# Normalised rows made by ScalarE instead of VectorE, and mixing straight from PSUM, in two stages of a four-layer kernel

**Trace summary.** The page is one execution under the profiler, slowest core; times in us unless marked ns, Lnnn a source line. Parts: engine busy times, 40 slices in busy tenths (PEclk is TensorE's granted clock), DMA queues, the critical chain, the costliest instruction groups (busy, mean ns, idle before and its releaser), DMA issues. The chain is left out here.

```text
span 3320.6 us, 71151 instructions
## 1 busy us (share of the span) xinstructions
PE 2583.4 (78%) x20225; PEld 1850.6 (56%) x20225; DVE 2163.6 (65%) x4802; ACT 1618.4 (49%) x3575; POOL 774.8 (23%) x1113
## 2 busy tenths in 40 slices
PE   4657759999998787997659999967658999983380
PEld 2334443449887435997337777665435666652270
DVE  5967975237788534776946666566968888843266
ACT  1545513332264444667536666632245777761253
POOL 0001100000000375555422222101242222203563
PEclk7989979999999898998879999988889999975695
DMA  3093100111191011223675555200094555510123
GB/s 101 0 234 115 45 13 19 38 41 51 42 154 57 32 53 57 69 70 123 212 128 71 70 70 70 36 1 0 19 269 59 70 70 70 70 33 22 59 83 105
DMA packets 316138, 240.94 MB, mean 73 GB/s; under 512 B 27068, under 2 KB 297836, under 8 KB 315692
## 3 DMA queue, kind: packets, MB, share of 16 engines
q1 hardware_dynamic: 288248, 202.91, 30.8%
q0 software_dynamic: 19072, 28.28, 2.9%
q10 hardware_dynamic: 8704, 8.39, 0.9%
HBM read 139.83 MB, written 96.51 MB: 71 GB/s over the span
## 5 line engine op out<-in xcount | busy, mean ns | idle before, releaser
L2609 ACT ACTIVATE h_pt<-h_ps 128x384 f32<-128x384 f32 (+1 forms) x1024 | 543.1, 545 | 278.6 <-PE h_ps L2518 143.5
L2358 DVE TENSOR_REDUCE h_nm<-h_ps 128x4 f32<-128x1024 f32 (+1 forms) x448 | 539.0, 1218 | 158.7 <-PE h_ps L2489 62.2
L1850 DVE TENSOR_SCALAR e_wt<-w 128x1156 f32 (+1 forms) x208 | 139.7, 672 | 180.6 <-PEq L1624 87.0
L1893 POOL DMA_INDIRECT results<-e_y,e_ykey x208 | 209.5, 1007 | 183.6 <-DVE e_y L1882 179.4
L2537 PE MATMUL h_ps_o<-h_pt,h_vp 128*32 128x256 f32 (+1 forms) x4096 | 246.8, 358 | 1.3 <-ACT h_pt L2609 1.3
L1940 ACT ACTIVATE e_hid<-e_ps_h,e_wt 128x128 f32<-128x128 f32 x688 | 201.4, 370 | 17.3 <-PE e_ps_h L1914 15.5
L1914 PE MATMUL e_ps_h<-e_hT,e_wt 128*128 128x128 f32 x1376 | 196.9, 282 | 6.2 <-DVE e_wt L1850 2.7
L2523 PE MATMUL h_ps<-h_sq,h_sk 128*128 128x256 bf16 x1024 | 193.4, 275 | 9.4 <-ACT h_pt L2609 4.5
L1922 PE MATMUL e_ps_o<-e_wt,e_hid 128*128 128x128 f32 x1376 | 193.1, 279 | 3.8 <-ACT e_hid L1940 3.1
L2460 PE MATMUL h_ps<-h_sk,h_sq 128*128 128x256 bf16 x1024 | 156.1, 276 | 40.7 <-DVE h_identb L2340 34.7
L1914 PEld LDWEIGHTS e_ps_h<-e_hT,e_wt 128*128 128x128 f32 x1376 | 172.3, 194 | 21.7 <-ACT e_hid L1940 11.5
(11 more groups left out here) (458 smaller groups left out, 6337.1 us busy)
## 6 DMA issues: line engine op xcount, KB each, us to landing
h_sk<-k_stack SPq DMA_DIRECT2D x192, 128.0 KB
q_stack<-p_parts SPq DMA_DIRECT2D x64, 256.0 KB, 3.3
h_sq<-q_stack SPq DMA_DIRECT2D x64, 256.0 KB
sorted_rows<-pad SPq DMA_DIRECT2D x26, 520.0 KB, 12.2
e_xt<-sorted_rows SPq DMA_DIRECT2D x104, 130.0 KB, 2.2
e_got<-results SPq DMA_DIRECT2D x24, 512.0 KB, 5.0
k_stack<-p_parts SPq DMA_DIRECT2D x32, 384.0 KB, 3.2
b_tz<-ktab SPq DMA_DIRECT2D x32, 256.0 KB, 7.2
```

What stands on the lines that cost most here:

```text
L1850: dve.tensor_scalar(wt[j % 4][:, :], w[:, :, :].rearrange("p e w -> p (e w)")[:, ds(at, wc)], 1.0, None, ALU.mult).then_inc(e_w.sem, 1)
L1893: gp.indirect_dma_start(ys[:, :], bass.IndirectOffsetOnAxis(ap=key[m // 4][:, m % 4:m % 4 + 1], axis=0), y[m][:, :], None).then_inc(return ...
L2358: dve.tensor_reduce(to, got, AX, ALU.max, negate=True).then_inc(s["mx"].sem, 1)
L2609: act.activation(pt[g % 2][:, j, :], ps_2[:, h % 2, 0:SW], ACT.Exp, scale=scale).then_inc(s["ex"].sem, 1)
```

**Timings so far.**

- time of the kernel, median of 3 runs: 3324.29 us (3306.95 to 3326.48)
- profiled execution, its own time: 3322.41 us
- span of the profile: 3320.6 us
- mean granted TensorE clock: 0.902
- busy: TensorE / VectorE / ScalarE / GpSimd: 78% / 65% / 49% / 23%
- convolution input stage, 72 to 160 us: VectorE / ScalarE / TensorE busy: 82.0 / 54.4 / 57.1 of 88 us
- state stage, 2305 to 2370 us: VectorE / ScalarE / TensorE busy: 61.2 / 14.8 / 40.6 of 65 us

**Computes.**

```python
# first layer, input of the mixer; x comes in as _layernorm(residual) and is normalised once more
h = _layernorm(x, norm_gamma, norm_beta)
uvg = h @ in_w + in_b
u, v, g = jnp.split(uvg, 3, axis=-1)                  # 256 channels each
u = jax.nn.silu(_depthwise_conv(u, conv_w, conv_b))   # 3 taps along the sequence

...
# last layer, mixer; x comes in as _layernorm(residual), the result is added to the residual
shifted = jnp.pad(x, ((0, 0), (1, 0), (0, 0)))[:, :-1]
inp = mix * x + (1.0 - mix) * shifted
h = jax.nn.relu(jnp.einsum('bsd,ed->bse', inp, W_in) + b_in)

def step(state, h_t):
    state = state * decay + h_t
    return (state, state)
_, states = jax.lax.scan(step, zeros, swapaxes(h, 0, 1))
return jnp.einsum('bsd,ed->bse', swapaxes(states, 0, 1), W_out) + b_out
```

**Patch.** In the convolution input stage ScalarE makes the normalised rows, as `x * rstd + shift` with `shift = -mean * rstd` made once by VectorE, four activations of 128x128 a unit. The rows and the turned rows get one buffer for each of the 4 slots (SBUF, PSUM) instead of one in all, and all later parts of the pipeline move one step back. In the state stage ScalarE makes the normalised rows in the same way; it also writes the older token's part, scaled by `1 - mix`, from PSUM into SBUF, and VectorE does the mixing in one pass that reads the new token's part from PSUM. There the turned rows have 3 PSUM banks, the projection 2, and the loops of TensorE and ScalarE are written out instead of running as a hardware loop. The pipeline is one step deeper there too.

```diff
@@ -557,24 +557,23 @@
             u_all = sb("u_all", [P, TPB, NB, INNER], stack=st_u)
             with ExitStack() as st:
                 S = 4
-                nrm = sb("a_nrm", [P, UT, P], stack=st)
+                nrm = [sb(f"a_nrm{j}", [P, UT, P], stack=st) for j in range(S)]
+                shift = sb("a_shift", [P, NT], stack=st)
                 hT = [sb(f"a_hT{j}", [P, U], stack=st) for j in range(S)]
                 up = [sb(f"a_up{j}", [P, CB, 2, SEQ + 2], stack=st) for j in range(S)]
                 cv = [sb(f"a_cv{j}", [P, CB, 2, SEQ], stack=st) for j in range(S)]
                 rv = [sb(f"a_rv{j}", [P, CB, 2, SEQ], stack=st) for j in range(S)]
-                ps_t = bank("a_ps_t", st)
+                ps_t = bank("a_ps_t", st, S)
                 ps_u = bank("a_ps_u", st, CB)
                 ps_r = bank("a_ps_r", st, CB)
                 with pool.loop_block(NU) as block:
-                    ch0 = n_chain[0] + S
+                    ch0 = n_chain[0] + 1 + S
 
                     @block.vector
                     def _(dve):
+                        link(dve, dve.scalar_tensor_tensor(shift[:, :], mean[:, :], -1.0, rstd2[:, :], ALU.mult, ALU.mult))
                         for j in range(S):
                             link(dve, dve.memset(up[j][:, :, :, :], 0.0))
-
-                        def normed(n, j, r):
-                            norm_tiles(dve, fr_a.nrm, nrm, x_res, n * UT, UT, rstd2, fr_a.tps.last(n, 1))
 
                         def keep(n, j, r):
                             for b in range(CB):
@@ -600,14 +599,14 @@
                                                          c("cw", b * 3 + 2, 1), cv[j][:, b],
                                                          ALU.mult, ALU.add).then_inc(a_c.sem, 1)
 
-                        staggered(dve, NU, S, (0, normed), (4, keep), (2, convolve))
+                        staggered(dve, NU, S, (5, keep), (3, convolve))
 
                     @block.tensor
                     def _(pe):
                         pe.wait_ge(chained, ch0)
 
                         def turn(n, j, r):
-                            turn_tiles(pe, fr_a.tps, ps_t[:, 0, :], nrm, UT, fr_a.nrm.now(n, 1), fr_a.hT.last(n, 1))
+                            turn_tiles(pe, fr_a.tps, ps_t[:, j, :], nrm[j], UT, fr_a.nrm.now(n, 1), fr_a.hT.ago(n, 1, S))
 
                         def project(n, j, r):
                             pe.wait_ge(*fr_a.hT.now(n, 1))
@@ -626,16 +625,24 @@
                                                        rv[j][:, b, t // TPB, h * P:(h + 1) * P], ident)
                                 ins.then_inc(a_tr.sem, 1)
 
-                        staggered(pe, NU, S, (1, project), (0, turn), (3, turn_u))
+                        staggered(pe, NU, S, (2, project), (0, turn), (4, turn_u))
 
                     @block.scalar
                     def _(act):
                         act.wait_ge(chained, ch0)
 
+                        def normed(n, j, r):
+                            act.wait_ge(*fr_a.tps.ago(n, 1, S))
+                            for t in range(UT):
+                                tile = ds(n * UT + t, 1)
+                                ins = act.activation(nrm[j][:, t, :], x_res[:, tile, :].rearrange("p o d -> p (o d)"), ACT.Identity,
+                                                     scale=rstd2[:, tile], bias=shift[:, tile])
+                            ins.then_inc(fr_a.nrm.sem, 1)
+
                         def keep(n, j, r):
                             act.wait_ge(*fr_a.tps.now(n, 1))
                             act.wait_ge(*a_proj.ago(n, CB, S))
-                            act.activation(hT[j][:, :], ps_t[:, 0, :], ACT.Identity, bias=c("bet0"), scale=c("gam0")
+                            act.activation(hT[j][:, :], ps_t[:, j, :], ACT.Identity, bias=c("bet0"), scale=c("gam0")
                                            ).then_inc(fr_a.hT.sem, 1)
 
                         def biased(n, j, r):
@@ -653,7 +660,7 @@
                                 down = bass.AP(end.tensor, end.offset, [list(end.ap[0]), [SEQ, 2], [-1, SEQ]])
                                 act.activation(rv[j][:, b], down, ACT.Silu).then_inc(a_silu.sem, 1)
 
-                        staggered(act, NU, S, (1, biased), (0, keep), (3, silu))
+                        staggered(act, NU, S, (2, biased), (0, normed), (1, keep), (4, silu))
 
 
             with ExitStack() as st:
@@ -2778,39 +2785,35 @@
         stats(x_res)
         with ExitStack() as st:
             S = 3
-            nrm = sb("s_nrm", [P, UT, P], stack=st)
-            hT = [sb(f"s_hT{j}", [P, 2, SEQ + 1], stack=st) for j in range(S)]
+            nrm = [sb(f"s_nrm{j}", [P, UT, P], stack=st) for j in range(S)]
+            old = [sb(f"s_old{j}", [P, 2, SEQ + 1], stack=st) for j in range(S)]
+            shift = sb("s_shift", [P, NT], stack=st)
             mixed = [sb(f"s_mix{j}", [P, 2, SEQ], stack=st) for j in range(S)]
             rel = [sb(f"s_rel{j}", [P, 2, SEQ], stack=st) for j in range(S)]
             state = [sb(f"s_state{j}", [P, 2, SEQ], stack=st) for j in range(S)]
             dec = sb("s_dec", [P, SEQ], stack=st)
             omix = sb("s_omix", [P, 1], stack=st)
-            ps_t = bank("s_ps_t", st)
-            ps_h = bank("s_ps_h", st)
+            ps_t = bank("s_ps_t", st, S)
+            ps_h = bank("s_ps_h", st, 2)
             ps_o = bank("s_ps_o", st, S)
             with pool.loop_block(NU) as block:
-                k_set = n_chain[0] + 3 + S
+                k_set = n_chain[0] + 4 + S
 
                 @block.vector
                 def _(dve):
                     for j in range(S):
-                        link(dve, dve.memset(hT[j][:, :, :], 0.0))
+                        link(dve, dve.memset(old[j][:, :, :], 0.0))
+                    link(dve, dve.scalar_tensor_tensor(shift[:, :], mean[:, :], -1.0, rstd[:, :], ALU.mult, ALU.mult))
                     link(dve, dve.memset(dec[:, :], 1.0))
                     link(dve, dve.tensor_scalar(dec[:, :], dec[:, :], c("decay"), None, ALU.mult))
                     link(dve, dve.tensor_scalar(omix[:, :], c("mix"), -1.0, 1.0, ALU.mult, ALU.add))
 
-                    def normed(n, j, r):
-                        norm_tiles(dve, fr_s.nrm, nrm, x_res, n * UT, UT, rstd, fr_s.tps.last(n, 1))
-
                     def mix(n, j, r):
 
                         dve.wait_ge(*fr_s.hT.now(n, 1))
                         dve.wait_ge(*s_pr.ago(n, 1, S))
-                        dve.tensor_scalar(mixed[j][:, :, :], hT[j][:, :, 0:SEQ], omix[:, :], None, ALU.mult
-                                          ).then_inc(s_in0.sem, 1)
-                        dve.wait_ge(*s_in0.now(n, 1))
-                        dve.scalar_tensor_tensor(mixed[j][:, :, :], hT[j][:, :, 1:], c("mix"), mixed[j][:, :, :],
-                                                 ALU.mult, ALU.add).then_inc(s_in.sem, 1)
+                        dve.scalar_tensor_tensor(mixed[j][:, :, :], ps_t[:, j, :].rearrange("p (b t) -> p b t", b=2), c("mix"),
+                                                 old[j][:, :, 0:SEQ], ALU.mult, ALU.add).then_inc(s_in.sem, 1)
 
                     def scan(n, j, r):
                         dve.wait_ge(*s_re.now(n, 1))
@@ -2827,7 +2830,7 @@
                                           ).then_inc(s_x.sem, 1)
                         count(dve, x_res, n * UT, UT, *s_x.now(n, 1))
 
-                    staggered(dve, NU, S, (0, normed), (4, added), (2, scan), (1, mix))
+                    staggered(dve, NU, S, (5, added), (1, mix), (3, scan))
 
                 @block.gpsimd
                 def _(gp):
@@ -2842,12 +2845,12 @@
                 @block.tensor
                 def _(pe):
                     def turn(n, j, r):
-                        turn_tiles(pe, fr_s.tps, ps_t[:, 0, :], nrm, UT, fr_s.nrm.now(n, 1), fr_s.hT.last(n, 1))
-
-                    def project(n, j, r):
+                        turn_tiles(pe, fr_s.tps, ps_t[:, j, :], nrm[j], UT, fr_s.nrm.now(n, 1), s_in.ago(n, 1, S))
+
+                    def project(n, j, r, h):
                         pe.wait_ge(*s_in.now(n, 1))
-                        pe.wait_ge(*s_re.last(n, 1))
-                        pe.matmul(ps_h[:, 0, :], c("win3"), mixed[j][:, :, :].rearrange("p b t -> p (b t)"),
+                        pe.wait_ge(*s_re.ago(n, 1, 2))
+                        pe.matmul(ps_h[:, h, :], c("win3"), mixed[j][:, :, :].rearrange("p b t -> p (b t)"),
                                   start=True, stop=True).then_inc(s_pr.sem, 1)
 
                     def project_out(n, j, r):
@@ -2859,25 +2862,41 @@
                                             start=True, stop=True)
                         ins.then_inc(s_o.sem, 1)
 
-                    staggered(pe, NU, S, (2, project), (0, turn), (3, project_out))
+                    for n in range(NU + 4):
+                        if 0 <= n - 2 < NU:
+                            project(n - 2, (n - 2) % S, (n - 2) // S, (n - 2) % 2)
```

(26 more changed lines are left out.)

**Estimate beforehand.** The ScalarE-TensorE ring was to pace the convolution stage (8 us more) and VectorE the state stage (20 us less), all else unchanged: 3324.3 + 8 - 20 = 3312 us, between 3296 and 3326.

**After the run.** The kernel now needs 0.69% more time.

| | before | after |
|---|---|---|
| time of the kernel, median | 3317.97 us | 3343.6 us |
| ratio, with its 95% interval | | 1.0069 (1.0053 to 1.0086) |
| profiled execution, its own time | 3322.41 us | 3322.66 us |
| convolution input stage, first memset to the end of the last copy | 62.8 to 170.1: 107.4 us | 61.5 to 199.5: 138.0 us |
| state stage, first memset to the end of the last statistics | 2292.6 to 2385.1: 92.5 us | 2327.6 to 2402.2: 74.6 us |

The kernel became 0.69% slower, about 23 us, and the forecast was 12 us faster. The two profiled executions take the same time although the medians lie 25 us apart.

The account below looks back on a forecast made before the run.

Parts of the forecast that it names:

- a ring of 6.4 us a step: Convolution stage: ScalarE and TensorE wait for each other; four activations lengthen 4.86 us by 1.55 us, and this sets the pace.
- the state stage would give 20 us: State stage, paced by VectorE: 16 x 1.5 = 24 us saved, less 4 us for fill and slower TensorE stretches.
- The price of an activation of 128x128 with scale and bias: Convolution stage, ScalarE: 10.88 / 28 = 0.39 us each, so four normalising activations add 1.55 us a step.
- the size of the convolution stage's loss: Convolution stage: 8 us more (0 to 14), from some 12 full steps at 6.4 us and one more step of depth.
- the old average of 84.8 / 15 = 5.65 us: Convolution stage before: average step over the stage, loop ends and table loads included, beside 4.86 us from bias to bias.
- fewer loop turns: Convolution stage: fewer loop turns for table loads, counted within the estimate of 8 us more; no size of its own.
- the case that ends slower: Convolution ring meets table loads and low TensorE clock every turn, costs 20 us; state stage gives 10: 3334 us; 0.02 slower by over 1%.
- the ring through the last SiLU: Convolution stage: ScalarE waits 1.69 us while TensorE turns the last SiLU output and makes the first product; 4.86 us bias to bias.
- the forecast 3.6: State stage: VectorE's 5.09 us a unit falls by 1.5 us to 3.6 us without normalising and the first mixing pass.

**Why the prediction was wrong.**

**The main cause.** In the convolution stage the change gives ScalarE four more activations a step, at a place where ScalarE and TensorE wait for each other within the same step. The stage went from 107.4 to 138.0 us. With the rows given back to VectorE and all else of the change kept, it took 108.5 us, and the kernel 0.9957 of the time before (0.9937 to 0.9977). With the rows left on ScalarE but TensorE's turning of the rows and of the SiLU output each moved one step back, so that TensorE's next product no longer stands behind what ScalarE makes in the same step, it took 106.6 us, and the kernel 0.9957 (0.9926 to 0.9987). The convolution half of the change alone cost 1.26% (0.79 to 1.73). So it's not the amount of ScalarE's work that cost the time, but that it stands in this ring of waits.

**What held.** The prediction said that ScalarE's biases, rows, channel copy and SiLUs and TensorE's turning and product would form a ring of 6.4 us a step and take over the pace from VectorE: at the high clock the step measured 6.39 us in the changed kernel and 6.40 us where TensorE was kept busy with unread products. It said that the state stage would give 20 us: the trace shows 92.5 to 74.6 us, 17.9 us less. The state half alone made the kernel 0.29% faster (0.13 to 0.46). The price of an activation of 128x128 with scale and bias, 0.39 us each in a row of them, was right: four took 1.63 us against 1.55.

On this the Trainium skill, "ScalarE: Activation LUTs", section "What ACT_TABLE_LOAD costs", says that an activation takes 186 ns and 0.833 ns a column, about 93 ns more for each per-partition operand, and that neighbours overlap by about 93 ns. That makes 479 ns for one with two such operands and 128 columns, and an estimate of 1.64 us for four. By that rule the traces agree: 482 ns and 1.63 us.

**The step that failed** is the size of the convolution stage's loss: 8 us were forecast, with 0 to 14 as its bounds, and it was 30.6 us. Two things were wrong in it.

1. *The new step was compared with the wrong old one.* The prediction set 6.4 us a step, free of table loads and loop ends, against the old average of 84.8 / 15 = 5.65 us, which has them in it; it counted on fewer loop turns to make up for that. But ScalarE ran three turns of its hardware loop before and after, and a turn with its two table loads of 1.28 us cost 4.2 us before and 3.3 to 3.9 us with the four activations in it, where unread products kept the clock high. Like against like, a step went from 4.86 to 6.40 us, so the four activations were added in full. With the clock kept high by three unread products in each of TensorE's waits, the time from the first bias to the last was 105.3 us against 84.8 before, 20.5 us more, and the stage took 128.8 us, 21.4 us more.
2. *The clock of TensorE.* The sum took every step at the high clock and kept the low one, at 20 us with the table loads, for the case that ends slower, which got a chance of 0.02. But the granted clock of the stage's middle fell from 0.94 to 0.79 and 0.78, between the levels of 1.2 and 2.4 GHz. Where it is low, ScalarE waits about 3 us for the product instead of 1.7, and steps take 7.3 to 8.6 us. With the unread products the clock was back at 0.94: the low clock cost 11.3 us between the first bias and the last, and 9.2 us of the stage. The 21.4 us of the activations and the 9.2 us of the clock are the 30.6 us.

The sum from the first bias to the last comes out of these parts. Before, twelve full steps of 4.86 us and three shorter ones (4.6, 3.6 and 4.9) make 71 us, and three loop ends of 4.2 us bring that to 84; 84.8 was measured. After, twelve steps of 6.4 us and three of about 5 make 92 us, three loop ends of at most 3.9 us bring that to some 103, and 105.3 us was measured with the clock kept high; the low clock brings it to the 116.6 us of the changed kernel.

The parts also show why there was so little to win. VectorE needed 5.8 us a unit before (its normalising began at 115.99 us in one unit and at 121.77 in the next), and the ring 4.86 us and a quarter of 4.2 us, 5.9 us: the two were even, so by these numbers work taken off VectorE alone would hardly have shortened the stage.

**A second ring, not seen.** The prediction described the ring through the last SiLU only. With that one alone taken away (the turning of the SiLU output done one step later) the stage fell from 138.0 to just 128.8 us, and TensorE still waited 43.6 us for the rows. Since ScalarE makes the rows after the biases of the same step, and TensorE turns them before it goes on, the change had made a ring of its own.

**Behind the stage.** The stage behind the first mixer, the first expert layer, took 492.7 us before and 497.6 us after. It took 497.6 to 499.6 us in all five kernels in which ScalarE makes the rows of the convolution stage, and 492.7 to 494.1 us in the three in which VectorE does. These 5 us are part of the slowdown. In the changed kernel's trace TensorE is busy 4.7 us longer there with the same matmuls; why isn't settled, and the prediction took this stage as unchanged.

**The sum.** 30.6 + 4.9 - 17.9 = 17.6 us by the traces, against 23 us (18 to 29) by the ratio of the whole kernels. The difference isn't explained.

**What to carry to other kernels.**

Before work is moved to an engine with idle time, ask what the engine waits for in it: if it waits for an engine that waits for it in turn, within the same step of the pipeline, the moved work is added to the ring in full, however idle the engine looks (ScalarE was busy 19 of 30 us and had no slack to give: 1.55 us of new work made the step 1.54 us longer). Put a new producer a whole step ahead of its consumer in both queues; here one step more of lag at two places turned a stage of 138.0 us into one of 106.6 us, and at one of them alone into 128.8 us. When a new step is set against an old one, take both with table loads and loop ends or both without: an average over a stage has them in it, a step read from a timeline may not. And price the step at both clocks if TensorE is going to wait more.

**What the runs showed of the hardware.**

The scans of the state stage got slower though their instruction didn't change: 32 of them took 20.4 us before and 26.6 us after, and the longest went from 0.93 to 1.71 us.

```profile
L2819 DVE TENSOR_TENSOR_SCAN s_state<-s_dec,s_rel 128x256 f32<-128x256 f32 x32 | 20.4, 680 | 4.4 <-ACT s_rel L2877 4.4
L2822 DVE TENSOR_TENSOR_SCAN s_state<-s_dec,s_rel 128x256 f32<-128x256 f32 x32 | 26.6, 870 | 0.0
```

In the unit at 2359 us the two scans begin 0.11 us after GpSimd's add of the bias, which reads and writes SBUF for 1.26 us, and take 2.29 us together instead of 1.25; in units without an overlap they take 1.26 us. Before, the add fell in nearly every unit beside other instructions of VectorE (the add of the result, which took 0.67 to 0.69 us with or without it). The Trainium skill, "SBUF — State Buffer", section "SBUF: two separate sides", has a rule for this: a VectorE instruction with two SBUF inputs and a GpSimd instruction that reads SBUF take a shared pair of ports in turn, each for its whole length. The trace agrees with it: 2.29 - 1.25 = 1.04 us, nearly the 1.15 us that the add still had to run. The trace of before has one case of its own: a mixing pass with two SBUF inputs that began 0.22 us after an add of 1.30 us took 1.64 us, where the others took 0.75:

```profile
2299.04 1.30 POOL L2837 TENSOR_TENSOR x_res<-x_res,spread 128x512 f32 x1 [1.07 <-DVE s_nrm L412]
...
2299.26 1.64 DVE L2812 SCALAR_TENSOR_TENSOR s_mix<-s_hT,pack,s_mix 128x512 f32<-128x512 f32 x1
```

GpSimd's add waits for the normalised rows, which now come from ScalarE, so it starts at another place in VectorE's order and falls beside the scans. That gave back some 6 us. It accounts for why a unit took 4.2 us ((2367.53 - 2359.14) / 2) instead of the forecast 3.6: the scans of two such units took 2.29 and 1.54 us instead of 1.25, on average 0.66 us more. No run here moved the add alone.

TensorE's clock was low where its work was thinned by waits: it ran 85 matmuls in 19.25 of 30 us before at a granted clock of 0.94, 62 in 18.84 of 30 us after at 0.79, and 89 in 19.10 of 30 us at 0.94 once its two parts stood a step later. So the busy time alone doesn't tell the clock, as the low clock itself makes it longer. Whether the length of the waits or the smaller amount of work in the same time brought the clock down isn't separated: the run with unread products changed both, and the run with the later parts too.
